# Score gathers straight into the score tiles, joined in chunks during node pass 1; masks for second scans; the reciprocal in edge pass 0

### Which function is being tuned?

```python
# layer 0: N = 50000, H = 8, C = 256
h = (x @ W).reshape(N, H, C)
a_src = jnp.einsum('nhc,hc->nh', h, att_src)
a_dst = jnp.einsum('nhc,hc->nh', h, att_dst)
e = jax.nn.leaky_relu(a_src[src] + a_dst[dst], NEG_SLOPE)
m = jax.ops.segment_max(e, dst, num_segments=N)
e = jnp.exp(e - m[dst])
denom = jax.ops.segment_sum(e, dst, num_segments=N)
alpha = e / (denom[dst] + EPS)
out = jax.ops.segment_sum(h[src] * alpha[:, :, None], dst, num_segments=N)
return out.mean(axis=1) + bias
# around both layers: h = relu(layernorm(x)); x = x + layer(h)
```

### What does the change do?

- Gathers write each column's eight source logits into the score tile and its sixteen target logits into one tile; the columns' indices are read from the lists, without a loop, copies or cleared tiles. Fully used lists (196 columns) take this way; a longer list has one of its own.
- Seven chunks of 28 columns are joined (added, leaky ReLU, masks, maximum, first forward scan), six of them between tiles of node pass 1, every 65 tiles.
- In place of the second scans, a mask for the first and one for the last target of each lane are joined with what other lanes hold.
- The division leaves the softmax: the sums stay in a tile, edge pass 0 inverts seven columns at a time.
- In both node passes the moments are put together by four small operations for a whole step in place of one aggregate for each tile; in node pass 1 the normed rows are added a step at a time.
- Some tiles of the lists are freed or made again where they are used.

```diff
+CHUNK = 28
...
         def root(step):
             k, t = step % SL, s.tiles(step)
             need(act, s.moments, step + 1)
-            act.activation(s.std[:, k, 0:t], s.mv[:, k, 0:t, 1], ACT.Sqrt, bias=s.T.eps[:, 0:1]).then_inc(s.rooted, 1)
+            act.activation(s.std[:, k, 0:t], s.m2[:, k, 0:t], ACT.Sqrt, bias=s.T.eps[:, 0:1],
+                           scale=1.0 / s.S.IN).then_inc(s.rooted, 1)
...
         def moments_of(step):
-            v.drain()
-            for t in range(s.tiles(step)):
-                mm = v.bn_aggr(s.mv[:, step % SL, t, :], s.stats[:, step % SL, t, :])
-            mm.then_inc(s.moments, 1)
+            k, t = step % SL, s.tiles(step)
+            stats, gap, halves = s.stats[:, k, 0:t, :], s.gap[:, k, 0:t], s.halves[:, k, 0:t, :]
+            v.drain()
+            v.tensor_tensor(gap, stats[:, :, 1], stats[:, :, 4], ALU.subtract)
+            v.tensor_tensor(halves, stats[:, :, 1:3], stats[:, :, 4:6], ALU.add)
+            v.drain()
+            v.scalar_tensor_tensor(out=gap, in0=gap, scalar=IN / 4.0, in1=gap, op0=ALU.mult, op1=ALU.mult)
+            v.drain()
+            v.tensor_tensor(s.m2[:, k, 0:t], halves[:, :, 1], gap, ALU.add).then_inc(s.moments, 1)
...
-        def add_rows(n):
-
-            v.drain()
-            v.tensor_tensor(s.bt[:, s.spot(n), :], s.bt[:, s.spot(n), :], s.ht[:, s.spot(n), :],
-                            ALU.add).then_inc(s.evacuated, 1)
+        def add_rows(step):
+            at = s.at(step, SL)
+            v.drain()
+            v.tensor_tensor(s.bt[:, at, :], s.bt[:, at, :], s.ht[:, at, :], ALU.add).then_inc(s.evacuated, s.tiles(step))
...
-            if n:
-                add_rows(n - 1)
+            if n and n % B == 0:
+                add_rows(step - 1)
...
+                if between:
+                    between(n)
...
+        s.both = sb("both", [P, S.LW, 2 * S.H0])
+        s.own, s.dst = s.both[:, :, 0:S.H0], s.both[:, :, S.H0:2 * S.H0]
+        s.at = sb("at", [P, s.cols], I32)
...
+    def gather(s, pool, out_src, out_dst, id_src, id_dst, signal):
+        N, H = s.S.N, s.S.H0
+        pool.indirect_dma_start(
+            out=out_src, out_offset=None, in_=s.logits.rearrange("n c -> (n c)").rearrange("(n o) -> n o", o=1),
+            in_offset=bass.IndirectOffsetOnAxis(ap=id_src, axis=0),
+            bounds_check=N * 2 * H - 1, oob_is_err=False).then_inc(signal, 16)
+        pool.indirect_dma_start(
+            out=out_dst, out_offset=None, in_=s.logits[:, :],
+            in_offset=bass.IndirectOffsetOnAxis(ap=id_dst, axis=0),
+            bounds_check=N - 1, oob_is_err=False).then_inc(signal, 16)
+    def gathered_through(s, j):
+        return sum(32 * (b - a) for a, b in s.chunks[j % 2:j + 1:2])
     def pool(s, pool, trips):
...
+        T, K, few, mark = s.T, EDGE_COLS, s.few, s.T.mark["pool"]
+        pool.wait_ge(s.listed, 1)
+        for j, (a, b) in enumerate(s.chunks):
+            if j >= 2:
+                pool.wait_ge(s.gathered[j % 2], s.gathered_through(j - 2))
+            for c in range(a, b):
+                s.gather(pool, T.score[:, c, :], s.both[:, c, :], s.at[:, c:c + 1], T.dst[:, c:c + 1], s.gathered[j % 2])
+        with pool.If(trips > few):
...
+    def list_rows(s, v):
+        v.tensor_scalar(s.at[:, :], s.T.src_at[:, 0:s.cols], s.by, None, ALU.mult).then_inc(s.listed, 1)
+    def penalties(s, v):
+        keys = s.T.cross.keys
+        for pen, key in ((s.head_pen, keys[:, 1:2]), (s.tail_pen, keys[:, 0:1])):
+            v.tensor_scalar(pen[:, :], s.T.dst[:, 0:s.S.LW], key, LOW, ALU.not_equal, ALU.mult)
+        for n in (s.cols, s.S.LW):
+            v.memset(s.T.sums[:, n:n + EDGE_COLS // 2, :], 1.0)
+            v.memset(s.T.score[:, n:n + EDGE_COLS // 2, :], 0.0)
+    def join(s, v, a, b):
...
+        score, own, dst = T.score[:, a:b, :], s.own[:, a:b, :], s.dst[:, a:b, :]
         for t in (score, own):
             v.tensor_tensor(t, t, dst, ALU.add)
         v.drain()
         for t in (score, own):
             v.scalar_tensor_tensor(out=t, in0=t, scalar=SLOPE, in1=t, op0=ALU.mult, op1=ALU.max)
         v.drain()
-        v.tensor_tensor(score, score, last(T.low_pad[:, 0:n], H), ALU.add)
-        v.tensor_tensor(own, own, last(T.low_own[:, 0:n], H), ALU.add)
+        v.tensor_tensor(score, score, last(T.low_pad[:, a:b], H), ALU.add)
+        v.tensor_tensor(own, own, last(T.low_own[:, a:b], H), ALU.add)
         v.drain()
+        v.tensor_tensor(dst, score, own, ALU.max)
+        v.drain()
+        for h in range(H):
+            v.tensor_tensor_scan(s.dst[:, a:b, h], T.low_start[:, a:b], s.dst[:, a:b, h],
+                                 s.dst[:, a - 1, h:h + 1] if a else LOW, ALU.add, ALU.max)
+        v.drain()
+    def join_chunk(s, v, j):
+        v.wait_ge(s.gathered[j % 2], s.gathered_through(j))
+        s.join(v, *s.chunks[j])
...
+        own, fwd, bwd = scorer.own, scorer.dst, T.sums
...
                 act.wait_ge(shifted, 1)
                 act.activation(score[:, 0:n, :], score[:, 0:n, :], ACT.Exp).then_inc(exped, 1)
+                act.wait_ge(shifted, 2)
                 act.activation(own[:, 0:n, :], own[:, 0:n, :], ACT.Exp).then_inc(exped, 1)
...
-            scorer.clear(v)
-            N1.dve(v)
+            scorer.list_rows(v)
+            every = N1.end * CHUNK // scorer.cols + 10
+            early = [j for j in range(len(scorer.chunks)) if every * (j + 1) < N1.end]
+            def between(n):
+                if n == 20:
+                    scorer.penalties(v)
+                if n % every == 0 and n:
+                    scorer.join_chunk(v, n // every - 1)
+            N1.dve(v, between)
+            for j in range(len(early), len(scorer.chunks)):
+                scorer.join_chunk(v, j)
             trips = trips_of(v)
 
+            def backward(n):
+                for h in range(H):
+                    v.tensor_tensor_scan(bwd[:, 0:n, h][:, ::-1], T.low_start[:, 1:n + 1][:, ::-1],
+                                         fwd[:, 0:n, h][:, ::-1], LOW, ALU.add, ALU.max)
+                v.drain()
+                v.tensor_copy(cross.vals[:, 0, :], fwd[:, n - 1, :])
+                v.tensor_copy(cross.vals[:, 1, :], bwd[:, 0, :])
+                v.drain()
             def run(n):
-
-                held(v, scorer.kept, 6 * trips, T.mark["dve"])
-                scorer.finish(v, n)
-                cross.maxima_dve(v, T.psum, score, fwd, bwd, T.low_start, n, ready, done, 1)
-                v.tensor_tensor(bwd[:, 0:n, :], bwd[:, 0:n, :], own[:, 0:n, :], ALU.max)
-                v.drain()
-                v.tensor_tensor(score[:, 0:n, :], score[:, 0:n, :], bwd[:, 0:n, :], ALU.subtract)
+                if n > scorer.cols:
+                    scorer.join_all(v, trips)
+                backward(n)
+                cross.join_maxima(v, T.psum, ready, done, 1)
+                for pen, top in ((scorer.head_pen, cross.before), (scorer.tail_pen, cross.total)):
+                    for h in range(H):
+                        v.scalar_tensor_tensor(out=bwd[:, 0:n, h], in0=pen[:, 0:n], scalar=top[:, h:h + 1],
+                                               in1=bwd[:, 0:n, h], op0=ALU.add, op1=ALU.max)
+                    v.drain()
+                v.tensor_tensor(score[:, 0:n, :], score[:, 0:n, :], bwd[:, 0:n, :], ALU.subtract).then_inc(shifted, 1)
                 v.tensor_tensor(own[:, 0:n, :], own[:, 0:n, :], bwd[:, 0:n, :], ALU.subtract).then_inc(shifted, 1)
+                for pen in (scorer.head_pen, scorer.tail_pen):
+                    v.tensor_scalar(pen[:, 0:n], pen[:, 0:n], 0.0, None, ALU.is_equal)
+                v.wait_ge(exped, 1)
+                for h in range(H):
+                    v.tensor_tensor_scan(fwd[:, 0:n, h], T.keep[:, 0:n], score[:, 0:n, h], 0.0, ALU.mult, ALU.add)
+                v.drain()
+                backward(n)
+                v.sem_inc(ready, 1)
                 v.wait_ge(exped, 2)
-                cross.sums_dve(v, T.psum, score, fwd, bwd, T.keep, T.low_start, n, ready, done, 2)
                 v.tensor_tensor(own[:, 0:n, :], own[:, 0:n, :], last(T.own[:, 0:n], H), ALU.mult)
-                v.drain()
-                v.tensor_tensor(bwd[:, 0:n, :], bwd[:, 0:n, :], own[:, 0:n, :], ALU.add)
-                v.drain()
-                v.tensor_scalar(bwd[:, 0:n, :], bwd[:, 0:n, :], 1e-16, None, ALU.add)
-                v.drain()
-                v.reciprocal(bwd[:, 0:n, :], bwd[:, 0:n, :])
-                v.drain()
-                v.scalar_tensor_tensor(out=score[:, 0:n, :], in0=score[:, 0:n, :], scalar=1.0 / H,
-                                       in1=bwd[:, 0:n, :], op0=ALU.mult, op1=ALU.mult)
+                v.wait_ge(done, 2)
+                v.tensor_copy(cross.total[:, :], T.psum[:, 2, 0:H])
+                v.tensor_copy(cross.before[:, :], T.psum[:, 3, 0:H])
+                v.drain()
```

(153 more changed lines are left out.)

20 lines of the change are left out of this document (7 added, 13 removed).

### What does the profiler show before the change?

The page is one execution under the profiler, slowest core; times in us unless marked ns, Lnnn a source line. Parts: engine busy times, 40 slices in busy tenths (PEclk is TensorE's granted clock), DMA queues, the critical chain, the costliest instruction groups (busy, mean ns, idle before and its releaser), DMA issues. The chain is left out here.

```text
span 3393.8 us, 56694 instructions
## 1 busy us (share of the span) xinstructions
PE 2655.8 (78%) x11735; PEld 2003.2 (59%) x11735; DVE 2651.6 (78%) x7424; ACT 1493.3 (44%) x3893; POOL 1993.1 (59%) x2041
## 2 busy tenths in 40 slices
PE   0079999698889810799999999999999963766563
PEld 0068888576667610687777777777777751332231
DVE  7777877699999927677778777778877757988885
ACT  0068888588888810233333333333333322443431
POOL 0045555277777760666666666666666655777775
PEclk9999999899999955899999999999999986887776
DMA  1179999588888820344444444444444454556554
GB/s 63 44 272 354 354 355 355 217 291 302 297 302 298 285 56 34 114 131 136 131 129 130 127 129 129 136 132 128 130 129 129 129 134 134 209 203 210 196 202 99
DMA packets 253079, 622.46 MB, mean 183 GB/s; under 512 B 52732, under 2 KB 160735, under 8 KB 242120
## 3 DMA queue, kind: packets, MB, share of 16 engines
q1 hardware_dynamic: 169784, 423.82, 34.6%
q0 software_dynamic: 83088, 196.52, 21.7%
HBM read 279.18 MB, written 366.47 MB: 190 GB/s over the span
## 5 line engine op out<-in xcount | busy, mean ns | idle before, releaser
L911 PE MATMUL psum<-r,n_hT 128*128 128x272 f32 (+1 forms) x3128 | 856.7, 397 | 56.1 <-ACT n_hT L871 56.0
L1624 DVE SCALAR_TENSOR_TENSOR e_out<-psum,e_wts,e_out 128x256 f32<-128x256 f32 x1372 | 660.5, 481 | 174.4 <-issue 114.3
L1420 PE MATMUL psum<-w_high,e_high 128*128 128x512 f32 x1568 | 689.5, 440 | 0.9 <-DVE e_low L1579 0.9
L911 PEld LDWEIGHTS psum<-r,n_hT 128*128 128x128 f32 x3128 | 535.7, 191 | 150.3 <-ACT n_hT L871 93.1
L1420 PE MATMUL psum<-w_high,e_low 128*128 128x512 f32 x1568 | 619.6, 395 | 0.0
L1420 PE MATMUL psum<-w_low,e_high 128*128 128x512 f32 x1568 | 618.9, 395 | 0.0
L847 POOL TENSOR_TENSOR n_h_base<-n_x,bias_b 128x1280 f32<-128x1280 f32 (+1 forms) x79 | 226.9, 2875 | 295.8 <-DMA hx<-n_h_base 206.5
L1335 POOL DMA_INDIRECT heads<-e_fx,e_heads_at x196 | 198.4, 1012 | 333.8 <-DVE e_fx L1597 270.4
L1420 PEld LDWEIGHTS psum<-w_high,e_low 128*128 128x128 f32 x1568 | 295.7, 189 | 68.8
L1420 PEld LDWEIGHTS psum<-w_low,e_high 128*128 128x128 f32 x1568 | 297.6, 190 | 49.2
L1420 PEld LDWEIGHTS psum<-w_high,e_high 128*128 128x128 f32 x1568 | 296.2, 189 | 50.5 <-DVE e_low L1579 1.3
(11 more groups left out here) (436 smaller groups left out, 4972.8 us busy)
## 6 DMA issues: line engine op xcount, KB each, us to landing
hx<-n_h_base SPq DMA_DIRECT2D x78, 1280.0 KB, 5.7
f<-n_out SPq DMA_DIRECT2D x78, 660.0 KB, 6.4
n_x<-in_x_dram SPq DMA_DIRECT2D x78, 640.0 KB, 4.6
n_x<-hx SPq DMA_DIRECT2D x78, 640.0 KB, 5.2
out_dram<-n_base SPq DMA_DIRECT2D x78, 640.0 KB
ulist<-e_fx SPq DMA_DIRECT2D x28, 896.0 KB
flist<-e_fx SPq DMA_DIRECT2D x28, 896.0 KB, 4.5
ulist<-e_h POOLq DMA_DIRECT2D x28, 896.0 KB, 7.4
```

The source lines that it names most:

```text
L911: mm = nc.tensor.matmul(s.bank(n), s.hT[:, n % TURNS, k, :], s.R[:, k, :], start=k == 0, stop=k == KC - 1)
L1420: mm = nc.tensor.matmul(T.psum[:, u, :], d[:, k % 2, c, :], w[:, c, u * BANK:(u + 1) * BANK], start=c == 0 and n == 0, stop=c == KC - 1 an ...
L1624: mm = v.scalar_tensor_tensor(out=mine, in0=T.psum[:, h // PER, (h % PER) * S.C0:(h % PER + 1) * S.C0], scalar=w[:, h:h + 1], in1=mine, op ...
```

### What were the times without the change?

| | before |
|---|---|
| median of three runs | 3391.61 us |
| the profiled execution's own time | 3395.39 us |
| its span in the trace | 3393.8 us |
| TensorE matmul busy | 2655.8 us (78%) |
| VectorE busy | 2651.6 us (78%) |
| ScalarE busy | 1493.3 us (44%) |
| GpSimd busy | 1993.1 us (59%) |
| mean granted TensorE clock | 0.92 |

### What did the forecast say?

The prediction took the gathers to bound the stage after node pass 0, with the softmax behind them. From 3391.6 us, minus 79 (gathers), minus 36 (softmax), plus 5 (edge pass 0) gave about 3282 us, range 3258 to 3318.

### Faster or slower?

New time over old: 0.991, so faster.

The median of four runs is 3361.78 us (3357.59 to 3363.88) against 3391.64 us before: a ratio of 0.991, 95% interval 0.9893 to 0.9928. The kernel became 30 us faster where 110 us were forecast, and the time lies above the range. All times are those of fast runs; one slow run, of 8020.83 us with the additions of node pass 1 made tile by tile again, is left out.

What follows compares the result with a forecast made beforehand.

Steps and rivals of the forecast that it cites:

- What bounded the kernel: After node pass 0: gathers end the stage, VectorE stands 60.4 us for them, and all of the softmax follows on the path.
- worst case: Drained moments 0.5 us a step in both node passes (79 us), joins 36 us, open reciprocals 14 us: 3405 us; slower 0.03.
- Node pass 1: Paced by VectorE, it should end near 1165 us, a little before the gathers.
- The joins: In node pass 1: six joins add 30 us.
- The moments: In node pass 1: four small dependent operations replace five of 0.16 us, plus 0.3 us a step.
- the addition: In node pass 1: five additions of 0.43 us with drains become one of about 1.5 us, minus 1.0 us a step.
- Gathers: On GpSimd: 392 at 1.35 us, 530 us instead of 596 us, starting 13 us earlier; some 79 us sooner.
- Softmax: Behind the gathers on VectorE: 45 us in place of 86, 41 us off, less a few us for the last chunk's join.
- The masked operations: In the softmax: they replace second scans of 0.60 us each and were put at half.
- The reciprocal, the joins and the first scans: In the softmax: the 10.0 us reciprocal leaves; joining and first scans go into chunks, about 5 us of them remaining.
- Edge pass 0: Gets 28 reciprocals of 56 columns, about 0.4 us each, mostly hidden under TensorE: plus 5 us.

### Why was the prediction wrong?

The direction was right, the size not: 30 us instead of 110 us. In the traces some 72 us lie between the forecast and the result: 40 us because the gathers (GpSimd's indirect DMAs) and node pass 1 began later, 15 us because the gathers took longer, 17 us because node pass 1 ended after them, 6 us in the softmax, less 6 us in what lies behind it. Point by point:

- **What bounded the kernel: right for before, not for after.** VectorE stood 60.4 us behind node pass 1 until the gathers were through, and the softmax lay behind them. The forecast had the gathers end last after the change too, at about 1182 us, with node pass 1 a little ahead of them. They ended at 1237.5 us, and node pass 1 only at 1254.8 us.
- **The step that failed: node pass 0 was left out of the sum.** The forecast priced the new moments, four small operations with two SBUF inputs in place of five one-input aggregates, only where VectorE sets the pace, and took node pass 0 to end when it did before: it put the cost there at nothing and gave no reason. It ended 42 us later, and with it everything behind it shifted. The main cause of the small gain is this: in node pass 0 GpSimd adds the bias to each step's rows in 2.9 us, and VectorE's subtraction of 5 elements waited for these adds, 1240 ns on average instead of 168 ns. Taking the aggregates back in node pass 0 alone brought the time to 3319.9 us, 42 us less; leaving GpSimd's adds out, with the four operations kept, brought it to 3317.4 us. Both had even steps of 5.69 us. The forecast's worst case had a cost of 0.5 us a step in both passes, the right size for node pass 0, but put it down to drains; with GpSimd idle the drained chain cost node pass 0 nothing. The trace of before held the clue: VectorE's small operation for the scales (two SBUF inputs) took 290 ns on average in node pass 0 (215 to 640 us, first line) and 166 ns in node pass 1 (700 to 1190 us, second line):

```profile
L942 DVE SCALAR_TENSOR_TENSOR n_norm_by<-n_mv,n_norm_by 128x5 f32<-128x5 f32 x73 | 21.1, 290 | 5.7 <-issue 0.3
...
L942 DVE SCALAR_TENSOR_TENSOR n_norm_by<-n_mv,n_norm_by 128x5 f32<-128x5 f32 x72 | 11.9, 166 | 5.8 <-issue 0.6
```

  That two-input operations of VectorE and GpSimd operations that read SBUF shut each other out stands in the Trainium skill, "SBUF — State Buffer", section "SBUF: two separate sides", and this trace bears it out: the subtraction took 2.37 us where it began inside GpSimd's add, and 0.17 us in node pass 1, where GpSimd adds nothing.
- **Node pass 1: mis-sized by about 48 us.** The forecast took 0.7 us off each of 78 steps of 6.73 us (1.0 us less for one long addition of normed rows in place of five, 0.3 us more for the four moment operations) and added 30 us for six joins; the pass should have shrunk by 25 us and grew by 22.7 us. The joins were right: moving them all behind the pass shortened it by 31 us (and won nothing, since they then stood behind it). The moments were right too: with the aggregates a step takes 6.73 us with five additions and 6.35 us with one, with the four operations 7.04 us and 6.63 us, so the four cost 0.28 to 0.31 us. The term that was mis-sized is the addition: VectorE saves about 1.0 us by its rows, but the step became only 0.38 to 0.41 us shorter, and 0.6 us in each of 78 steps is 47 us. Where the rest goes is argued from the trace, not shown: before, VectorE waited for no other engine in 700 to 1190 us; in the changed kernel it waits 0.40 us a step for ScalarE's results (34.8 us), while ScalarE waits for VectorE as before (93.7 us for the moments, with the joins in it; before, 85.6 us for moments and scales). Moving the addition behind the moments turned the wait for them into one for the scales and shortened the step by only 0.17 us. Of the 48 us at most some 17 us show in the time, since the gathers ended that much ahead of the pass and would have held VectorE next.
- **Gathers: the count was right, the pace and its cause not.** 392 gathers took 545 us, 1.39 us each, against an estimate of 1.35 us; they started 40 us later than forecast because node pass 0 ended later. At 1.00 us each and 0.30 us between them they would have taken 510 us; 20 us went to gathers that took longer and 15 us to three pauses of 4 to 6 us, whose cause stays open. What the forecast did not see at all is that a gather issued just behind the start of VectorE's long addition took 2.1 to 2.3 us instead of 1.0 us. In the changed kernel 11 gathers took over 1.5 us. With the addition moved by one tile, at steps of 6.46 us, 55 did, VectorE stood 51 us behind the pass for the gathers, and the kernel took 3402.8 us; with the aggregates in both passes, at steps of 6.35 us, 67 did, VectorE stood 56 us, and it took 3353.9 us, 34 us more than with the aggregates in node pass 0 alone, though node pass 1 was shorter in both. A step as short as forecast, 6.0 us, was not run.
- **Softmax: 56.5 us with the last join instead of about 50 us.** The masked operations, which replace the second scans, were put at half a scan. They took almost as long: eight of them 3.93 us against 4.25 us. The reciprocal, the joins and the first scans left as counted.
- **Edge pass 0: right.** The reciprocals moved there were put at 0.4 us each and 5 us in all. They took 486 ns each; from the first to the last weighted addition the pass went from 1385 to 1389 us.

### What carries over to other kernels?

Before replacing a one-input operation of VectorE by one that reads two tensors in SBUF, look at what GpSimd does in the same stage, and compare the mean time of like operations between a stage where GpSimd computes and one where it does not. A stage that is not changed for its own sake can set the price: give every stage that shares the edited helper a line in the sum, even if the edited engine has idle time there. And where two free-running loops hold each other up, a shorter step in one can cost the other more than it gains: write down both periods before tuning either.

### What did the runs show of the hardware that was not expected?

- A gather on GpSimd of 1.00 us takes 2.14 to 2.25 us when VectorE's two-input addition of 1.49 us began 0.1 to 0.2 us before it. The additions themselves kept to 1.49 us. The loops of VectorE and GpSimd fall into step for long stretches: five gathers to a step of 6.63 us, four to one of 6.46 us or 6.35 us, and the 392 gathers take 545 us in the first case and 597 and 596 us in the others. That the gathers wait for the addition is read from this alignment and from additions of 0.43 us leaving each gather at 1.25 us or less (though the 392 then took 556 us); by what path an addition holds up a gather was not tried.
- After the first join TensorE stood 3.36 us and its next group of four matmuls took 2.13 us instead of 1.06 us: the granted clock of the changed kernel was 0.50 in 799.5 to 804.5 us, which is 1.2 GHz, and 1.00 in 806 to 811 us. The windows of the trace show it:

```profile
799.50:804.50 5.00, 3.94 (x10) 3.08 (x11) 3.52 (x12) 3.96 (x11) 3.94 (x4) 0.50 0.88 324
806.00:811.00 5.00, 5.00 (x30) 4.18 (x29) 4.23 (x16) 4.98 (x16) 3.78 (x5) 1.00 0.85 325
```

The columns are the stretch, its length, the busy time of TensorE, its weight loads, VectorE, ScalarE and GpSimd, the granted clock, the DMA share and GB/s.
